# Strip transposes with a semaphore each, a shorter rounding chain and a split last tile in a fused transformer layer

**Profiler page.** How to read it: one execution, slowest core, us unless ns; L and a number is a source line. 1 busy time by engine, 2 the same in 40 slices (tenths; PEclk the granted TensorE clock), 3 DMA queues, 4 the chain that set the end, 5 groups by cost and what they waited for, 6 DMA issues and landing times.

```text
span 391.3 us, 7178 instructions
## 1 busy us (share of the span) xinstructions
PE 362.6 (93%) x2436; PEld 278.2 (71%) x2436; DVE 265.9 (68%) x929; ACT 210.1 (54%) x393; POOL 105.1 (27%) x111
## 2 busy tenths in 40 slices
PE   7998687999999999967999998999999999999990
PEld 4886555777767777745777776888888888878880
DVE  4756867687679867778556548866555655458885
ACT  4793667674948667475553553464344433333331
POOL 4021114230434221272321301334322233111111
PEclk9999898999999999975999999999999999999997
DMA  7949767679491955916920220014022210001111
GB/s 262 347 96 176 128 103 135 95 105 180 55 169 23 138 135 97 222 29 111 263 63 8 83 87 2 27 36 153 0 80 80 81 27 27 2 1 54 55 54 54
DMA packets 79841, 37.59 MB, mean 96 GB/s; under 512 B 68672, under 2 KB 72896, under 8 KB 79808
## 3 DMA queue, kind: packets, MB, share of 16 engines
q1 hardware_dynamic: 76928, 35.08, 40.2%
q10 hardware_dynamic: 2880, 2.10, 2.6%
HBM read 17.24 MB, written 2.10 MB: 49 GB/s over the span
## 4 chain that ended last, share of the span: by engine, by line
PE 65%; DMA 7%; ACT 6%; DVE 6%; issue 6%; SPq 5%; POOL 4%; ACTq 0%; POOLq 0%; DVEq 0%
PE bank L870 6%; PE bank L986 5%; PE s_pair L870 5%; PE bank L872 5%; PE bank L871 4%; PE s_pair L871 4%; PE s_pair L872 4%; PE st_pair L870 4%; PE st_pair L871 4%; PE st_pair L872 4%; PE bank L1085 4%; PE bank L1086 4%; SPq L248 4%; DMA QT<-QS 3%; PE st_pair L969 3%
## 5 line engine op out<-in xcount | busy, mean ns | idle before, releaser
L451 ACT ACTIVATE PTS<-st_pair 128x384 f32<-128x384 f32 x128 | 57.6, 489 | 35.3 <-PE st_pair L972 30.3
L659 DVE CUSTOM_DVE_ANT_0 SM<-s_pair,K 128x128 bf16<-128x128 f32 (+1 forms) x172 | 52.5, 352 | 23.2 <-PE s_pair L954 23.0
L331 POOL TENSOR_TENSOR RQ<-RQ,QS 128x256 f32<-128x256 f32 x32 | 22.2, 693 | 98.3 <-ACT QS L428 98.2
L316 POOL TENSOR_TENSOR GL<-gu_raw,GH 128x1024 fp32r<-128x1024 f32 x11 | 26.9, 2447 | 70.0 <-ACT GH L487 70.0
L573 ACT ACTIVATE f_a<-f_c 128x512 f32<-128x512 f32 x22 | 13.9, 632 | 57.0 <-DVE f_c L798 57.0
L969 PE MATMUL st_pair<-identb,maskb 128*128 128x256 bf16 x128 | 36.3, 284 | 8.0 <-ACT PTS L451 6.9
L870 PE MATMUL bank<-WQH,XH 128*128 128x512 f32 x80 | 36.1, 451 | 1.5 <-DVE WQL L628 1.5
L1085 PE MATMUL bank<-DH,IQ 128*128 128x512 f32 x88 | 34.4, 390 | 0.2 <-POOL DL L321 0.2
L428 ACT ACTIVATE QS<-RQ 128x768 bf16<-128x768 f32 x32 | 27.0, 849 | 13.6 <-DMA QT<-QS 13.5
L1086 PE MATMUL bank<-DL,IQ 128*128 128x512 f32 x88 | 34.2, 389 | 0.0
L659 DVE CUSTOM_DVE_ANT_0 SM<-bank,K 128x128 bf16<-128x128 f32 x84 | 26.4, 352 | 9.6 <-PE bank L954 9.6
(11 more groups left out here) (135 smaller groups left out, 914.4 us busy)
## 6 DMA issues: line engine op xcount, KB each, us to landing
gu_raw<-wgu SPq DMA_DIRECT2D x11, 512.0 KB, 3.8
w_raw<-wqkvo SPq DMA_DIRECT2D x6, 512.0 KB, 10.2
wd_raw<-wd SPq DMA_DIRECT2D x11, 256.0 KB, 3.2
RES<-x SPq DMA_DIRECT2D x4, 512.0 KB, 4.4
out<-o SPq DMA_DIRECT2D x8, 256.0 KB, 2.0
XR<-xT SPq DMA_DIRECT2D x3, 512.0 KB, 4.5
w_raw<-wqkvo ACTq DMA_DIRECT2D x4, 256.0 KB, 5.4
QT<-QS SPq DMA_TRANSPOSE x64, 3.9
```

The costliest lines, as they stand in the source:

```text
L316: nc.gpsimd.tensor_tensor(GL[:, slot, :], gu_raw[:, raw, :], GH[:, slot, :].bitcast(F32), ALU.subtract).then_inc(S["gu_lo"], 1)
L451: nc.scalar.activation(PTS[:, (2 * p + half) % R_PTS, :], st_pair[:, half, 0:SW], ACT.Exp, scale=-1.0).then_inc(S["pr"], 1)
L659: last = nc.vector.tensor_tensor_reduce(out=SM[:, (2 * p + half) % 3, cols], in0=bS[(2 * p + half) % 3][:, cols], in1=above, scale=1.0, sc ...
```

**Old kernel.**

| | us |
|---|---|
| median of 3 runs | 392.27 (390.8 to 392.5) |
| the profiled execution | 393.1 |
| its span | 391.3 |
| TensorE busy | 362.6 (93%) |
| VectorE busy | 265.9 (68%) |
| ScalarE busy | 210.1 (54%) |
| GpSimd busy | 105.1 (27%) |

**Reference program.**

```python
x = layernorm(x + attention(x, wq, wk, wv, wo))     # rotary on q and k, causal softmax
xf = x / 128
inter = silu(xf @ w_gate.T) * (xf @ w_up.T)         # 1376 channels
inter_q = trunc(clip(inter * 128, -128, 127))       # int8 values
down = inter_q @ w_down.T
out = trunc(clip(down * 128, -128, 127))            # int8 values
x = layernorm(x + out)
```

**Modification.** It has five parts.

- **A semaphore per transpose.** `stk0` to `stk3` become sixteen, `stk{octet}{tile}`. ScalarE ahead of a first piece waits for the two transposes that read its own strip. TensorE ahead of an octet's scores waits for four semaphores where it waited for one; SyncE (L285) and ScalarE's copy of an early up product (L482) wait for sixteen where they waited for four.
- **The second x split later.** On ScalarE `x_hi(1)` goes behind the second pieces of tiles 0 and 1, and each later first piece is directly followed by its second piece. On VectorE the low part goes behind the third piece of tile 2.
- **Four operations for the rounding.** ScalarE takes magnitude (times 128) and sign straight out of PSUM; its copy and VectorE's clip go. VectorE does minimum and subtraction, the rounding, a fused addition and multiplication by the sign, and a fused minimum (127) and addition of y. The normalisation of tile t-1 now stands ahead of tile t's operations, directly behind the statistics of tile t-1.
- **Three banks** for the down products; TensorE waits for the sign of the product three before.
- **The last token tile by column halves:** two products of 22 matmuls with 256 columns each, and VectorE's and ScalarE's operations on each half; the statistics of the halves are joined.

```diff
+DOWN = [(t, 0, C) for t in range(NTT - 1)] + [(NTT - 1, 0, C // 2), (NTT - 1, C // 2, C)]
...
-        sz = sb("sz", [P, 2, 6], F32)
+        sz = sb("sz", [P, 2, 2, 6], F32)
...
+        def down_bank(j):
+            return bank[2 + j % 3]
...
-                                               QS[:, a, t, (o % 2) * OCT * P:(o % 2 + 1) * OCT * P]).then_inc(S[f"stk{o}"], 16)
+                                               QS[:, a, t, (o % 2) * OCT * P:(o % 2 + 1) * OCT * P]).then_inc(S[f"stk{o}{a * NT + t}"], 16)
...
-                sp.wait_ge(S[f"stk{i}"], 64 * B)
+                for m in range(2 * NT):
+                    sp.wait_ge(S[f"stk{i}{m}"], 16 * B)
...
-                    wait(act, f"stk{i}" if half else f"stk{2 + i}", 64 * (n + half))
+                    wait(act, f"stk{i}{m}" if half else f"stk{2 + i}{m}", 16 * (n + half))
...
             w_hi(7)
+            first_piece(0, 0, 1)
+            sine(0, 2, DENSE[2][3])
+            second_piece(0, 0, 0)
+            second_piece(0, 0, 1)
             x_hi(1)
-            first_piece(0, 0, 1)
-            second_piece(0, 0, 0)
-            sine(0, 2, DENSE[2][3])
             sine(0, 3, DENSE[3][3])
-            second_piece(0, 0, 1)
             first_piece(0, 0, 2)
+            second_piece(0, 0, 2)
             first_piece(0, 0, 3)
-            second_piece(0, 0, 2)
             second_piece(0, 0, 3)
...
-            for t in range(NTT):
-                r = t % 2
-                act.wait_ge(S["dn"], t + 1)
-                if t >= 2:
-                    act.wait_ge(S["o_clip"], t - 1)
-                nc.scalar.activation(d_sb[:, r, :], bD[r][:, :], ACT.Copy, scale=128.0).then_inc(S["d_out"], 1)
-                act.wait_ge(S["o_clip"], t + 1)
-                nc.scalar.activation(d_a[:, r, :], d_c[:, r, :], ACT.Abs).then_inc(S["o_abs"], 1)
-                nc.scalar.activation(d_s[:, r, :], d_c[:, r, :], ACT.Sign).then_inc(S["o_sgn"], 1)
+            for j, (t, first, end) in enumerate(DOWN):
+                r, n = j % 2, end - first
+                act.wait_ge(S["dn"], j + 1)
+                wait(act, "o_half", j - 1)
+                nc.scalar.activation(d_a[:, r, 0:n], down_bank(j)[:, 0:n], ACT.Abs, scale=128.0).then_inc(S["o_abs"], 1)
+                wait(act, "o_cut", j - 1)
+                nc.scalar.activation(d_s[:, r, 0:n], down_bank(j)[:, 0:n], ACT.Sign).then_inc(S["o_sgn"], 1)
...
             w_lo(7)
+            rotate(0, 2, DENSE[2][3])
+            third_piece(0, 0, 0)
+            third_piece(0, 0, 1)
+            rotate(0, 3, DENSE[3][3])
+            third_piece(0, 0, 2)
             dve.wait_ge(S["xh"], 1)
             nc.vector.tensor_tensor(XL[1][:, :, :], XR[1][:, :, :], XH[1][:, :, :].bitcast(F32), ALU.subtract).then_inc(S["xl1"], 1)
-            third_piece(0, 0, 0)
-            rotate(0, 2, DENSE[2][3])
-            rotate(0, 3, DENSE[3][3])
-            for m in range(1, 4):
-                third_piece(0, 0, m)
+            third_piece(0, 0, 3)
...
-            for t in range(NTT):
-                r = t % 2
-                clip(t)
-                if t >= 1:
+            for j, (t, first, end) in enumerate(DOWN):
+                r, k, n = j % 2, t % 2, end - first
+                halves, wholes, part = d_n[:, r, 0, 0:n], d_n[:, r, 1, 0:n], z[:, k, first:end]
+                if t >= 1 and first == 0:
                     second_layernorm(t - 1)
...
+                nc.vector.tensor_scalar(halves, d_a[:, r, 0:n], 128.0, -QUARTER, ALU.min, ALU.add).then_inc(S["o_half"], 1)
...
+                nc.vector.tensor_scalar(wholes, halves, TO_HALVES, TO_WHOLES, ALU.add, ALU.add).then_inc(S["o_whole"], 1)
...
+                nc.vector.scalar_tensor_tensor(out=part, in0=wholes, scalar=FROM_WHOLES, in1=d_s[:, r, 0:n], op0=ALU.add, op1=ALU.mult).then_inc(S["o_cut"], 1)
...
+                nc.vector.scalar_tensor_tensor(out=part, in0=part, scalar=127.0, in1=y_tile(t)[:, first:end], op0=ALU.min, op1=ALU.add).then_inc(S["o_sum"], 1)
...
+                nc.vector.bn_stats(sz[:, k, first * 2 // C, :], part).then_inc(S["z_st"], 1)
+                if end == C:
+                    dve.wait_ge(S["z_st"], j + 1)
+                    nc.vector.bn_aggr(mz[:, k, 0:2], sz[:, k, 0:2 if first else 1, :].rearrange("p a s -> p (a s)")).then_inc(S["z_mv"], 1)
...
-                    pe.wait_ge(S[f"stk{o}"], 64 * (b + 1))
+                    for m in range(2 * NT):
+                        pe.wait_ge(S[f"stk{o}{m}"], 16 * (b + 1))
...
-            for t in range(NTT):
-                wait(pe, "d_out", t - 1)
+            for j, (t, first, end) in enumerate(DOWN):
+                wait(pe, "o_sgn", j - 2)
...
+                    to = down_bank(j)[:, 0:end - first]
+                    nc.tensor.matmul(to, a, DH[:, i, first:end], start=(i == 0), stop=False)
+                    last = nc.tensor.matmul(to, a, DL[:, i, first:end], start=False, stop=(i == NI - 1))
```

More of the change, by code:

```diff
@@ L194, in layer @@
         bD, bG, bU = bank[2:4], bank[4:6], bank[6:8]
+        def down_bank(j):
+            return bank[2 + j % 3]
         names = """w_in0 w_in1 w_in2 w_in3 w_in4 w_in5 w_in6 w_in7 w_in8 w_in9 k_in x_in0 x_in1 x_in2 x_in3 xh0 xl0 xl1 xt_in0 xt_in1 xn_in gu_in0 gu_in1 wd_in0 wd_in1
                    ident mask pads v_init w_hi w_lo xh xl
-                   proj vals t1 rope hi rest mid lo v_sb stk0 stk1 stk2 stk3 sc mx mp0 mp mt_t mt_c mq0 mq1 stt pr pv tt rd pk on oh ol yp
+                   proj vals t1 rope hi rest mid lo v_sb stk00 stk01 stk02 stk03 stk10 stk11 stk12 stk13 stk20 stk21 stk22 stk23 stk30 stk31 stk32 stk33 sc mx mp0 mp mt_t mt_c mq0 mq1 stt pr pv tt rd pk on oh ol yp
                    res ln_dve ln_var ln_rstd y_out yt yh yl
                    gu_hi gu_lo wd_hi wd_lo g_mm u_mm gu_out sil uv f_clip f_abs f_sgn f_whole iq
-                   dn d_out o_clip o_abs o_sgn o_whole o_dve z_var z_rstd z_out stored0 stored1""".split()
+                   dn o_abs o_sgn o_half o_whole o_cut o_sum z_st z_mv z_var z_rstd z_out stored0 stored1""".split()
         S = {n: ctx.enter_context(nc.semaphore("s_" + n)) for n in names}
@@ L851, in _ @@
                     second_layernorm(t - 1)
-                dve.wait_ge(S["o_abs"], t + 1)
-                whole(d_a[:, r, :], d_n[:, r, 0, :], d_n[:, r, 1, :], "o_whole", t * 2)
-                dve.wait_ge(S["o_sgn"], t + 1)
-                nc.vector.tensor_tensor(z[:, r, :], d_n[:, r, 1, :], d_s[:, r, :], ALU.mult).then_inc(S["o_dve"], 1)
-                dve.wait_ge(S["o_dve"], t * 4 + 1)
-                nc.vector.tensor_tensor(z[:, r, :], z[:, r, :], y_tile(t), ALU.add).then_inc(S["o_dve"], 1)
@@ L858, in _ @@
-                dve.wait_ge(S["o_dve"], t * 4 + 2)
-                nc.vector.bn_stats(sz[:, r, :], z[:, r, :]).then_inc(S["o_dve"], 1)
-                dve.wait_ge(S["o_dve"], t * 4 + 3)
-                nc.vector.bn_aggr(mz[:, r, 0:2], sz[:, r, :]).then_inc(S["o_dve"], 1)
-                dve.wait_ge(S["o_dve"], t * 4 + 4)
-                nc.vector.tensor_scalar(mz[:, r, 2:3], mz[:, r, 1:2], EPS, None, ALU.add).then_inc(S["z_var"], 1)
+                dve.wait_ge(S["o_abs"], j + 1)
+                nc.vector.tensor_scalar(halves, d_a[:, r, 0:n], 128.0, -QUARTER, ALU.min, ALU.add).then_inc(S["o_half"], 1)
@@ new lines, in _ @@
+                dve.wait_ge(S["o_half"], j + 1)
+                nc.vector.tensor_scalar(wholes, halves, TO_HALVES, TO_WHOLES, ALU.add, ALU.add).then_inc(S["o_whole"], 1)
+                dve.wait_ge(S["o_whole"], j + 1)
+                dve.wait_ge(S["o_sgn"], j + 1)
+                nc.vector.scalar_tensor_tensor(out=part, in0=wholes, scalar=FROM_WHOLES, in1=d_s[:, r, 0:n], op0=ALU.add, op1=ALU.mult).then_inc(S["o_cut"], 1)
+                dve.wait_ge(S["o_cut"], j + 1)
+                nc.vector.scalar_tensor_tensor(out=part, in0=part, scalar=127.0, in1=y_tile(t)[:, first:end], op0=ALU.min, op1=ALU.add).then_inc(S["o_sum"], 1)
@@ new lines, in _ @@
+                dve.wait_ge(S["o_sum"], j + 1)
+                nc.vector.bn_stats(sz[:, k, first * 2 // C, :], part).then_inc(S["z_st"], 1)
+                if end == C:
+                    dve.wait_ge(S["z_st"], j + 1)
+                    nc.vector.bn_aggr(mz[:, k, 0:2], sz[:, k, 0:2 if first else 1, :].rearrange("p a s -> p (a s)")).then_inc(S["z_mv"], 1)
+                    dve.wait_ge(S["z_mv"], t + 1)
+                    nc.vector.tensor_scalar(mz[:, k, 2:3], mz[:, k, 1:2], EPS, None, ALU.add).then_inc(S["z_var"], 1)
@@ L1071, in _ @@
                 up(NHALF * (NI - 1) + half, 0, half, half)
-            for t in range(NTT):
-                wait(pe, "d_out", t - 1)
+            for j, (t, first, end) in enumerate(DOWN):
+                wait(pe, "o_sgn", j - 2)
                 for i in range(NI):
-                    if t == 0 and i == 0:
+                    if j == 0 and i == 0:
                         pe.wait_ge(S["wd_lo"], NI - 3)
                         pe.wait_ge(S["iq"], NHALF * (NI - 3))
```

(9 more changed lines are left out.)

7 lines of the change are left out of this document (1 added, 6 removed).

**Estimate beforehand.** TensorE was taken to bound 69 to 165 us, with time lost around it. Gains of 3.6 (start), 2.7 (batch 3) and 0.4 (end), less 0.2 (waits), made 6.5: 386.6 for the profiled execution, 385.8 forecast; range 380.5 to 390.3.

**Effect.** Change in run time: -1.6%.

The changed kernel took **385.4 us** (median of 4 runs, 384.5 to 386.9) against 391.8 before, a ratio of 0.984 (95% interval 0.980 to 0.988). The profiled execution took 385.9, with a span of 384.1 against 391.3. The forecast was 385.8: 6.5 us less than the profiled execution of the kernel before, which lay 0.8 above its median.

The account below looks back on a forecast made before the run.

Parts of the forecast that it names:

- TensorE's wait: Batch 0, before 41.29 us: TensorE's idle wait goes with a semaphore per transpose, 2.0 us gained.
- The slow clock behind it: 41.4 to 45 us: TensorE's stretch at about half clock goes with the wait ahead of it, 1.6 us gained.
- Octet 2: Start of the kernel: octet 2's scores would ask before their fourth transpose lands, 0.5 us given back.
- "Worth 0" inside 69 to 165: Stage where TensorE is busy 95.36 of 96 us: removing ScalarE's waits for transposes there gains 0.
- Batch 3: ScalarE's 2.78 us wait before 168.29 us goes; 2.7 us gained.
- The clock: Rival, chance 0.21: slow stretches before 69 and from 180 to 185 us needn't occur, 4.2 us more, 381.6.
- The x split: Start: the later low part stalls TensorE 1.2 us at 24.54 us, so the first scores come 0.5 us later.
- The end: Behind the last product: last layer norm at E+10.43 against E+10.87 (E: last product but one), 0.4 us gained.
- that rival: Last tile: half-width products cost like whole ones, 3.1 us worse than forecast, 388.9; chance 0.08.
- TensorE's waits: Ahead of 16 octets: 48 more satisfied waits on TensorE, under 0.01 us each, taken as 0.2 us lost.
- The rival of 0.2 each: Stage where TensorE never stops: 48 waits undiminished at 0.2 us add 9.6 us, 395.2; chance 0.05.
- transposes land no earlier: Rival, chance 0.17: octet 2 lands about where it does now, only batch 3 and the end pay: 3.1, so 389.2.

Follow-up runs that it names:

- the end alone: The kernel before with the four operations, three banks and halved last tile, with the old semaphores and start: 391.58 us, ratio 1.0001.
- the second execution: The changed kernel run once more, unaltered, beside the one with the x split where it was and the last tile whole: 384.96 us, ratio 0.9835.
- the later second piece: The x split where it was and last tile whole, plus ScalarE's second piece of the next batch's last tile one step later: 387.49 us, ratio 0.9886.

**Why the prediction was right, point by point.**

- **A semaphore per transpose.** Right in place and nearly in size. TensorE's wait: forecast 2.0, measured 1.5, as 0.50 stayed before 39.39, for VectorE's maxima. The slow clock behind it: 1.6 forecast, 1.0 measured. Octet 2: 0.5 back forecast, 0.3 measured (a wait of 0.82). ScalarE's wait before 55.55: 1.0 and 1.06. That these belong to the semaphores is shown by the kernel with fine ones in batches 2 and 3 only, where they return to within 0.2. (Three issues of 1.32 us are 3.96, not "over 4"; the 6.02 went all the same.)
- **"Worth 0" inside 69 to 165** was the step that failed: 0.94 came there. The reason given, that TensorE doesn't stop, overlooks what ScalarE's wait of 2.32 us for a transpose does there: the exponentials behind it are late, and TensorE waits for them. ScalarE and TensorE in the kernel before:

```profile
98.28 0.84 ACT L428 ACTIVATE QS<-RQ 128x768 bf16<-128x768 f32 x1 [2.32 <-DMA QT<-QS]
...
102.37 0.28 PE L969 MATMUL st_pair<-identb,maskb 128*128 128x256 bf16 x1 [0.15 <-ACT PTS L451]
...
108.89 0.28 PE L969 MATMUL st_pair<-identb,maskb 128*128 128x256 bf16 x1 [0.23 <-ACT PTS L451]
```

  The idle time of 0.38 understates it. Idle time is counted from a product's modelled end, and a product normally starts before the one ahead of it ends; by the starts, the two places cost 0.43 and 0.38 more than after, and 0.13 was lost at 85.3. The loss follows the wait from kernel to kernel: with the end alone ScalarE waits 1.91 there and 0.51 is won; with the x split alone, whose transposes land as before while TensorE is later, 1.05 and 0.94; with fine semaphores in batches 2 and 3 only, no wait and 0.78 (an earlier one of 1.3, before 74.24, stays). So it is the wait that costs, and the finer semaphores are one way to be rid of it.
- **Batch 3.** Forecast 2.7, measured 2.89 net in the profiled execution: 4.35 won, 1.46 given back to transposes and maxima rows, which I had not named. That the two agree is luck. What was given back is mostly one transfer, the maxima rows issued at 184.83, which landed 5.28 us later; in the second execution of the same program the like transfer took 3.18, TensorE waits for neither, and batch 3 is worth 4.4. It was 4.2 with the semaphores alone and 3.7 with fine ones in batches 2 and 3 only. The term was too small.
- **The clock.** The rival was half right. The stretch from 171 was 13.65 us before and 13.65 with the end alone, and 3.41 or 6.83 with fine semaphores in batch 3. Two executions of one program, that with the x split where it was and the last tile whole, had 6.83 and 3.41 there and won 3.5 and 4.4 up to 185.74, so 3.41 us at the lower level cost 0.9 there (a wait of 0.81 for transposes followed in the second). With the x split alone the stretch was shorter too (10.24), ScalarE's wait stayed (2.76), and only 0.1 was won; how the rest divides between clock and wait the runs don't separate. The stretch at 60 went the other way in the profiled execution, and that was chance.
- **The x split.** Forecast +0.5, measured +0.3 (0.3 in the second execution, 0.9 in the trace with the last tile whole). TensorE stalled 1.08 at 24, forecast 1.2; GpSimd's subtraction in that chain took 0.67, forecast 0.75. The first three third pieces come 2 to 4 us sooner and won nothing: octet 2's scores wait 0.82 with the new order and 0.83 with the old. The fourth came 0.16 later, counted from the first sine, instead of 0.2 earlier.
- **The end.** Forecast 0.4, measured 0.65: five operations on 256 columns took 1.91, not 2.03. Half-width products ran every 0.12 us though their weight loads still took 188 to 192 ns: loads overlap products, and that rival falls; the gap of 0.66 ahead of each layer norm is there as forecast, and so is the idle first half. The Trainium skill's 107 ns for a load ("TensorE: Matmul & The Clock Gate", section "LDWEIGHTS (loading the stationary operand)") is not what these rows show; the measured 188 stands, and it is hidden. What three banks are worth by themselves no run shows.
- **TensorE's waits.** I took 0.2, from a bound of under 0.01 for each wait. That bound is too low for waits in a row: 448 more cost 10 to 12, or 0.02 to 0.03 each. The rival of 0.2 each is excluded. What the change's own 48 cost is not measured; 1.9 bounds it. And that transposes land no earlier is excluded by the start's gain.

In the sum 6.5 was forecast, and 7.2 measured by the spans, of which 0.67 lies ahead of the first sine. Without that they agree because errors cancel: the start gave 3.0 instead of 3.6 and the slow clock at 60 took back 0.95, while the long stage gave 0.94 and batch 3 and the end 0.4 more than forecast. So the mechanism was right, and that the sum fits this execution so closely is in part luck: in the second execution neither set-back occurred, and from the first sine on it was 9.3 shorter than the profiled execution before. That one was the fastest of its six runs (382.65, median 384.96). By the medians of the two comparisons the change gains 6.4 and 7.8.

**What to carry to other kernels.**

Where several transfers count on one semaphore, everyone who waits for it waits for the last; giving each its own is cheap as long as the waiting engine's queue runs ahead. Most of the gain is found where no other engine is the bound, but a stage in which one engine is busy 99% of the time can still hold some: compare the starts of like instructions, not the busy time. Splitting the last tile pays only if the engine that takes the first half is free when it is ready: check its list, not the producer's. An operation moved back to make room is late for someone too; follow it to the last engine that needs it before counting the gain.

**What was not expected of the hardware.**

**GpSimd ends with VectorE.** Timeline of VectorE and GpSimd at the start of the changed kernel:

```profile
14.62 1.22 DVE L633 TENSOR_TENSOR WQL<-w_raw,WQH 128x1024 fp32r<-128x1024 f32 x1
...
17.08 1.23 DVE L633 TENSOR_TENSOR WQL<-w_raw,WQH 128x1024 fp32r<-128x1024 f32 x1
...
23.55 1.22 DVE L762 TENSOR_TENSOR XL<-XR,XH 128x1024 fp32r<-128x1024 f32 x1
```

```profile
15.60 0.78 POOL L337 TENSOR_TENSOR RQ<-RQ,QS 128x256 f32<-128x256 f32 x1 [10.34 <-ACT QS L434]
17.96 0.87 POOL L337 TENSOR_TENSOR RQ<-RQ,QS 128x256 f32<-128x256 f32 x1 [1.58 <-ACT QS L434]
21.84 0.67 POOL L337 TENSOR_TENSOR RQ<-RQ,QS 128x256 f32<-128x256 f32 x1 [3.00 <-ACT QS L434]
23.98 1.31 POOL L337 TENSOR_TENSOR RQ<-RQ,QS 128x256 f32<-128x256 f32 x1 [1.48 <-ACT QS L434]
```

GpSimd's subtraction takes 0.67 alone. Begun during one of VectorE's two-input subtractions over 1024 columns, it ends 0.52 to 0.54 after that one ends (16.38 after 15.84, 18.83 after 18.31, 25.29 after 24.77; before, 22.33 after 21.80), whenever it began. So the x split, moved off the second subtraction (0.99 before, 0.87 now), fell on the last one (1.31; before, the last two together took 1.46): part of why the fourth third piece gained nothing. The Trainium skill's "SBUF — State Buffer", section "SBUF: two separate sides", calls the shared ports an exclusive lock for a whole instruction; the four cases agree with that.

**The same idle time, a different clock.** In every trace but that of the later second piece TensorE idles 1.4 us some 60 us in, and the stretch at half clock behind it was 0, 3.41 or 6.83 us long; for one and the same program 6.83 and 0. The Trainium skill's "TensorE: Matmul & The Clock Gate", section "What's actually happening", says of a kernel's start that the number of slow matmuls varies from run to run of the same kernel; these two executions show the like in the middle of one. At this place it made a difference of 1.1 us between them, and the late maxima rows in batch 3 (a landing of 5.28 us against 3.18) another 1.5: a single profile can hold that much luck.

**The first sine.** It came between 12.3 and 13.7 us in these executions (12.97 and 12.47 in two of one program), ahead of all that the kernels differ in; effects of 0.3 and 0.5 us are seen only against a nearby event of the same trace.
